# Attention of a two-block transformer in one program: an earlier condition for the q products, and one output projection piece in another place of TensorE's order

## The diff under test

The q products of a tile (pieces 0 and 1) wait for one count fewer of each half, that is for q's halves of the group before and not for k's; the k and v products (pieces 2 and 3), which come later in the step, now wait for k's. The output projection piece (j = 1, half = 1) of group g-2 is taken out of step 0, where it stood between the scores of unit 2 and the transposes of q and k, and put into step 1, between the scores of unit 3 and the values of the second half of group g-1.

```diff
@@ project
-                if 0 in pieces:
-
-
-                    if not isinstance(n, int) or n >= 4:
-                        pe.wait_ge(s["qkT_hi"], n * 2 - 2)
-                        pe.wait_ge(s["qkT_lo"], n * 2 - 2)
+                if n >= 4:
+                    halves = n * 2 - (2 if 2 in pieces else 3)
+                    pe.wait_ge(s["qkT_hi"], halves)
+                    pe.wait_ge(s["qkT_lo"], halves)
                 for piece in pieces:
@@ step, TensorE
                 if n == 0:
-                    if lies(g - 2):
-                        project_out(g - 2, None, 1, 1)
                     if lies(g + 1):
                         turn_qk(g + 1, 0, g * 2 + 4)
+                if n == 1 and lies(g - 2):
+                    project_out(g - 2, None, 1, 1)
                 if n in (1, 2, 3) and lies(g - 1):
                     values(g - 1, b - 1, 1, ((0, 1), (2,), (3,))[n - 1])
```

## The computation

```python
def _L1_xattn_ref(x, h_ctx_kv, wq, wk, wv, wo, wk_ctx, wv_ctx, q_norm_w, k_norm_w):
    B, L, _ = x.shape                      # 4, 256, 256; 16 heads of 128, 4 key/value heads
    q = (x @ wq).reshape(B, L, NUM_HEADS, HEAD_DIM)
    k = (x @ wk).reshape(B, L, NUM_KV_HEADS, HEAD_DIM)
    v = (x @ wv).reshape(B, L, NUM_KV_HEADS, HEAD_DIM)
    q = rms_norm(q, q_norm_w)
    k = rms_norm(k, k_norm_w)
    ...                                    # k_ctx, v_ctx from h_ctx_kv in the same way
    q = q * cos + rotate_half(q) * sin
    k = k * cos + rotate_half(k) * sin
    ...                                    # keys and values: context first, then own, causal mask
    scores = jnp.einsum('blhd,bmhd->bhlm', q, k_full) * scale + mask
    probs = jax.nn.softmax(scores, axis=-1)
    out = jnp.einsum('bhlm,bmhd->blhd', probs, v_full)
    return out.reshape(B, L, NUM_HEADS * HEAD_DIM) @ wo

x = x + _L0_xattn_ref(_layernorm(x), ...)
x = x + _L0_ffn_ref(_layernorm(x), ...)
x = x + _L1_xattn_ref(_layernorm(x), ctx, ...)
x = x + _L1_ffn_ref(_layernorm(x), ...)
```

## Baseline

| what | value |
|---|---|
| time, median of 3 | 898.89 us (897.91 to 899.37) |
| profiled execution's own time | 895.24 us |
| its span | 893.4 us |
| TensorE busy over the span | 813.0 us (91%) |
| VectorE busy | 687.2 us (77%) |
| ScalarE busy | 568.1 us (64%) |
| in the stretch 442 to 463 us (21 us): TensorE, VectorE, ScalarE busy | 20.64, 16.43, 19.07 us |
| granted clock of TensorE in that stretch | 1.00 |

### Profiler output for the unedited kernel

The page is one execution under the profiler, slowest core; times in us unless marked ns, Lnnn a source line. Parts: engine busy times, 40 slices in busy tenths (PEclk is TensorE's granted clock), DMA queues, the critical chain, the costliest instruction groups (busy, mean ns, idle before and its releaser), DMA issues. The chain is left out here.

```text
span 893.4 us, 16006 instructions
## 1 busy us (share of the span) xinstructions
PE 813.0 (91%) x5183; PEld 701.0 (78%) x5183; DVE 687.2 (77%) x1456; ACT 568.1 (64%) x1207; POOL 351.0 (39%) x404
## 2 busy tenths in 40 slices
PE   4898999999658999999999999999885899999995
PEld 3776788888546788887888788887663799999995
DVE  5775898888896887778778787877777488888882
ACT  2113332322228998889888898888853387777772
POOL 2100122223254564566545564465011344455423
PEclk9998999999889999999999999999997599999998
DMA  6001011110100010001100100000005678799832
GB/s 225 1 1 35 19 53 53 35 53 18 47 1 1 24 48 1 1 1 29 44 1 1 42 1 1 2 1 1 1 25 212 205 228 227 190 249 229 227 54 25
DMA packets 24249, 58.38 MB, mean 65 GB/s; under 512 B 5160, under 2 KB 11696, under 8 KB 23664
## 3 DMA queue, kind: packets, MB, share of 16 engines
q1 hardware_dynamic: 18128, 48.56, 16.9%
q0 software_dynamic: 5760, 7.87, 5.6%
q10 hardware_dynamic: 288, 1.05, 0.4%
HBM read 51.43 MB, written 6.03 MB: 64 GB/s over the span
## 5 line engine op out<-in xcount | busy, mean ns | idle before, releaser
L1320 DVE TENSOR_TENSOR PT_lo<-bank,PT_hi 128x384 fp32r<-128x384 f32 (+1 forms) x128 | 79.4, 621 | 39.3 <-ACT PT_hi L1048 39.2
L1041 ACT ACTIVATE probs<-probs,exp_rtotal 128x384 f32<-128x384 f32 (+1 forms) x128 | 85.8, 670 | 18.1 <-DVE exp_rtotal L1327 18.1
L1034 ACT ACTIVATE probs<-bank,exp_bias,r 128x384 f32<-128x384 f32 (+1 forms) x128 | 92.9, 726 | 4.2
L1313 DVE TENSOR_REDUCE negmax<-bank 128x1 f32<-128x384 f32 (+1 forms) x128 | 79.4, 621 | 11.2 <-PE bank L1148 9.7
L1592 POOL DMA_INDIRECT out_x<-d_y_rows,d_scatter_index x30 | 50.8, 1693 | 91.1 <-DVE d_y_rows L1807 86.6
L957 POOL TENSOR_TENSOR r<-means,c_minus_half 128x6 f32<-128x6 f32 x32 | 45.9, 1435 | 85.4 <-DVE means L1277 85.4
L1788 DVE TENSOR_TENSOR d_w_lo<-d_w_raw,d_w_hi 128x1024 fp32r<-128x1024 f32 x60 | 73.4, 1226 | 7.3 <-ACT d_w_hi L1621 6.7
L1048 ACT ACTIVATE PT_hi<-bank 128x384 fp32r<-128x384 f32 (+1 forms) x128 | 69.2, 541 | 12.1 <-PE bank L1157 12.0
L1157 PE MATMUL bank<-ident,probs 128*128 128x128 f32 x448 | 70.5, 274 | 1.8 <-ACT probs L1041 1.8
L88 PE MATMUL bank<-d_hT_of_slot_hi,d_w_lo 128*128 128x256 f32 x240 | 69.6, 290 | 2.7 <-DVE d_hT_of_slot_lo L1798 2.7
L948 POOL TENSOR_TENSOR squares<-q_rows 128x512 f32<-128x512 f32 x32 | 34.0, 1062 | 91.3 <-ACT kv_rows L999 90.4
(11 more groups left out here) (270 smaller groups left out, 2823.9 us busy)
## 6 DMA issues: line engine op xcount, KB each, us to landing
d_w_raw<-in_wd SPq DMA_DIRECT2D x60, 512.0 KB, 4.7
b_w_raw<-in_wb SPq DMA_DIRECT2D x17, 384.0 KB, 3.1
c_w_raw<-in_wqkv SPq DMA_DIRECT2D x4, 1024.0 KB, 4.9
c_wo_raw<-in_wo SPq DMA_DIRECT2D x4, 512.0 KB, 3.7
ctxT_raw<-in_ctxT ACTq DMA_DIRECT2D x2, 512.0 KB, 6.8
x<-in_x SPq DMA_DIRECT2D x2, 512.0 KB, 7.0
h_rows<-h SPq DMA_DIRECT2D x2, 512.0 KB, 5.2
out_x<-x SPq DMA_DIRECT2D x1, 1024.0 KB, 8.0
```

Of the source, the lines that this page charges most:

```text
L1034: act.activation(probs[:, slot, 0:keys], banks[slot][:, 0:keys], ACT.Exp, bias=bias[:, slot:slot + 1], scale=r[:, b % 4, n % 2, n // 2:n / ...
L1041: act.activation(probs[:, slot, 0:keys], probs[:, slot, 0:keys], ACT.Copy, scale=rtotal[:, slot:slot + 1]).then_inc(s["probs_ready"], 1)
L1313: v.tensor_reduce(negmax[:, slot:slot + 1], banks[slot][:, 0:keys], AX_X, ALU.max, negate=True).then_inc(s["negmax_done"], 1)
L1320: v.tensor_tensor(PT[1][at], banks[2 + j][:, 0:kt * P].rearrange("p (k n) -> p k n", k=kt), f32(PT[0][at]), ALU.subtract).then_inc(s["pT_l ...
```

## Measured

The edit hardly moved the run time (-0.44%).

The changed kernel takes 894.12 us (median of 6 runs, 892.49 to 897.22) against 899.13 us for the kernel before (6 runs, 894.79 to 899.8). The two medians differ by 5.0 us; the ratio that was estimated with a 95% interval is 0.9956 (0.9935 to 0.9977), so the change makes the kernel faster by 0.44%, about 4.0 us. Its profiled execution took 892.49 us with a span of 890.7 us (before 895.24 and 893.4); TensorE is busy for 813.1 us of it, as before (813.0).

The account below looks back on a forecast made before the run. TensorE was taken to set the attention's pace, busy nearly without a gap. About 4.5 us off its path and 2 to 2.5 back made about 2 us faster: 896.8 us, 8 times in 10 between 893.8 and 899.4.

Parts of the forecast that it names:

- the earlier q products: Step 6: q products stop waiting for k's low half; about 0.3 us in each of 15 waits, about 4.5 us won.
- the moved piece: Steps 0 and 1: moving the projection piece loses 0.1 to 0.25 us per group, some 2 us over the attention.
- both signs: Attention: the q products' change wins 4.5 us, the moved piece gives 2 to 2.5 us back.
- slower way: Exponential stall costs 0.4 us in 16 groups, step 6's gain is lost at the next transposes: 902.5 us; slower 0.11.
- The local sum: Step 1: unit 3's scores stand about 0.4 us, the piece covers the values' output wait; net 0.1 to 0.25 us lost.
- the misread row: Waits for the low half of the values' output, 2.1 us in 7 waits, were to be covered by the piece.

## Afterwards

### Why the prediction was right, and which of its terms were off

The main cause: in step 6 of each group TensorE no longer waits for the low half of k before it may overwrite a PSUM bank that holds only q. With this condition alone changed, the kernel took 893.75 us against 898.06 (ratio 0.9956, 0.9941 to 0.9971), and the attention in its trace was 4.34 us shorter. Moving the output projection piece won nothing: alone it made the attention in its trace 0.86 us longer, and the kernel took 898.09 us against 898.06 (ratio 1.0009, 0.9993 to 1.0025).

The lengths in this part run between markers: ScalarE's copies of the values' output, one in step 0 and one in step 4 of each group, which cut a group into two halves. The attention is counted from the first marker to the last. A plain half or group is one without a split of weights on ScalarE.

**The forecast.** It was 896.8 us against 898.89, with a range of 893.8 to 899.4: about 2 us faster, as 4.5 us won by the earlier q products less 2 to 2.5 us lost by the moved piece. Measured were 894.12 us and about 4.0 us, near the fast end of the range. Direction, mechanism and both signs were right; the loss was sized too large. Its own arithmetic was loose there: 0.1 to 0.25 us in 16 groups are 1.6 to 4.0 us, of which it took 2 to 2.5. Nor does the 902.5 us of its slower way follow from its terms: 0.4 us lost in 16 groups, with nothing won in step 6, make 898.89 + 6.4 = 905.3 us.

**The q products: 4.5 us forecast, 4.34 measured, and the agreement is partly luck.** The forecast took 0.3 us for each of 15 waits between 320 and 640 us. Of those, 12 lie in step 6 and 3 in step 2. With the condition alone changed, the 13 halves from a step 4 to a step 0 that hold such a step 6 (one lies before 320 us) are each 0.32 to 0.34 us shorter, which makes 4.3 us; a 14th, ahead of the first marker, wins another 0.32. The waits in step 2 also disappeared, and gained nothing: a half that held one lasted 13.03 us before and after. In these halves ScalarE splits the next weights (1.05 us) and VectorE makes their low half (1.23 us), and ScalarE's copy of the new q rows begins 9.97 us behind the marker with the earlier q products as without them, after 0.72 us idle until VectorE is done. TensorE was 0.33 us early at the q products and had lost all of it in later waits by its next values products, 14.55 us behind that marker in both kernels. So 15 waits of 0.3 us were counted where 14 of 0.33 paid: two errors that nearly cancel.

The forecast also took q's low half to be done when k's begins or shortly after. It is done 0.08 us after, and the q products now start 0.15 us behind its end (460.56 to 460.71), as they started 0.15 us behind the end of k's before (462.26 to 462.41): the wait was shortened to the next condition and not removed.

The Trainium skill, "Perfetto Trace Analysis", section "Optimization Strategy", says to find the gaps of the engine that one optimizes for, and to have what they wait for start sooner or end sooner. In step 6 the trace agrees (0.24 us idle per group, 0.33 won); in step 2 it does not: 0.30 us idle, 0.00 won. Here a gap of the busiest engine paid only where that engine set the next hand-over as well.

**What the won time met later.** The strongest way to the slower side was that ScalarE takes the time of step 6 back at the next transposes. It did not in the plain groups: with the condition alone changed a group went from 24.56 to 24.23 us, and TensorE's waits for the exponential between 320 and 640 us from 5 to 6, of which the sixth only moved into the stretch.

**The moved piece: 2 to 2.5 us forecast, 0.86 measured.** The forecast put 0.1 to 0.25 us on each of 16 groups. The size held where it was paid, 0.12 us; the step that failed is the count, since only 6 groups pay it, and one more pays 0.2 us.

- The local sum held. Without the piece in front of them the scores of unit 3 follow the transposes at once (443.78 to about 444.02) but stand until 444.46, the 0.4 us that was forecast, of which the profile lists 0.19. Behind them the piece covers a wait of about 0.2 us (told below, under the misread row). So by the transposition of unit 3's probabilities TensorE is 0.20 us late: it comes 12.22 us after that of unit 7 (442.08 to 454.30) instead of 12.02 (443.57 to 455.59).
- Only 0.12 of these 0.20 us reach the group's length, since ScalarE's copy of the transposed probabilities began 0.12 us behind their transposition before (456.19 to 456.31) and begins 0.04 us behind it now (454.90 to 454.94): 0.08 us of slack took up the rest.
- Only the plain half of a group from step 0 to step 4 loses it, two of every four (12.10 to 12.22 us). The other two carry a split of weights on ScalarE (1.05 and 1.07 us) and keep their length with the whole change: 13.03 and 13.04, 13.11 and 13.11. The last group but one, which has no q, k and v products left to make, kept its length too (11.92 and 11.91 us). In the last group the half from step 0 to step 4 went from 9.93 to 10.14 us, with a wait for the exponential that grew from 0.44 to 1.02 us. Six halves at 0.12 and this 0.2 make some 0.9 us.

**A misread row.** The forecast let the moved piece cover the listed waits for the values' output (2.1 us in 7 waits). All seven lie in step 5, 1.5 us behind the copy of the values' output in step 4 (409.24 behind 407.73, for example), and not in step 1, where the piece went. They stayed: 2.3 us in 7 waits with the whole change. In step 1 of the kernel before there was a wait of the same kind, too short to be listed, and that one the piece did cover: the values began 1.51 us behind the marker, as at the listed waits, and 0.25 us behind the start of a bf16 matmul (447.05 to 447.30), which is followed after 0.04 us where nothing waits.

**Why the piece's place mattered.** With the earlier q products kept and the piece put back into step 0, behind the transposition of unit 0's probabilities, the group took 24.22 us instead of 24.35, and TensorE's waits for the exponential went back from 19 to 6; the transposes of q and k stayed as early as in the changed kernel. The kernel took 894.44 us, which the times can't tell from 894.12. The piece is filler, and its use is in front of the scores of unit 3, where the exponential is still running.

### What to carry to other kernels

Count a PSUM bank's release by the bank: a semaphore that counts q's and k's halves in one sequence made products that touch only q's bank wait for k's too, and one count fewer was worth 0.33 us per group. Before pricing a wait from a list, place each one in its step and see which engine sets the end of that step: of two nearly equal waits, the one of 0.24 us paid in full and the one of 0.30 us not at all. A piece of independent work in the order of an engine pays only as far as it covers a wait; moved elsewhere, it covers one wait and bares another (here 0.2 us covered, 0.4 bared).

### What was not expected of the hardware

Taking away a wait won more than its listed idle time: 0.33 us where the profile listed 0.24. The trace shows why. The idle time is counted from the modelled end of the matmul before, 0.39 us behind its start, although the next one starts 0.23 us behind it where nothing waits. From start to start the distance was 0.63 us before (461.78 to 462.41) and is 0.30 us now (460.41 to 460.71): 0.33 us won. The slow restart was not won: the q product is followed by the next matmul after 0.31 us before (462.41 to 462.72) and 0.30 us now (460.71 to 461.01). By the same count a delay of 0.2 us can be missing from the list altogether (the values in step 1 of the kernel before, 447.05 to 447.30). And the distances between markers repeat within 0.01 to 0.02 us from kernel to kernel where nothing changed (13.03 to 13.05 and 13.10 to 13.12 us in all five traces, one trace for each kernel), so that a loss of 0.12 us per half group is plain in the trace, while the times of whole runs could not show it.
